# Attention with both heads' values side by side on TensorE and the masses summed on GpSimd

**Profiler page.** How to read it: one execution, slowest core, us unless ns; L and a number is a source line. 1 busy time by engine, 2 the same in 40 slices (tenths; PEclk the granted TensorE clock), 3 DMA queues, 4 the chain that set the end, 5 groups by cost and what they waited for, 6 DMA issues and landing times. The chain is left out here.

```text
span 3239.6 us, 35006 instructions
## 1 busy us (share of the span) xinstructions
PE 2861.2 (88%) x7927; PEld 1224.0 (38%) x7927; DVE 2066.7 (64%) x3308; ACT 1814.5 (56%) x4821; POOL 1377.9 (43%) x1512
## 2 busy tenths in 40 slices
PE   3998887789998789998889989869999999998998
PEld 1323233233334333333433333434344464444433
DVE  7888874788995489888388899463555514113142
ACT  4666643899994799997489999332222220111001
POOL 5777750677772377775077777100111102001010
PEclk9999998999999899999999999989899888999995
DMA  6777750777772477775177777210100010100000
GB/s 200 210 211 211 210 164 23 225 202 211 205 204 78 161 201 211 205 205 166 37 231 211 204 205 211 86 46 1 29 17 16 16 67 13 39 26 29 6 22 10
DMA packets 150183, 406.98 MB, mean 126 GB/s; under 512 B 37335, under 2 KB 45994, under 8 KB 149679
## 3 DMA queue, kind: packets, MB, share of 16 engines
q0 software_dynamic: 106432, 348.28, 37.3%
q1 hardware_dynamic: 42210, 53.84, 5.3%
q10 hardware_dynamic: 1338, 2.62, 0.2%
HBM read 383.27 MB, written 16.75 MB: 123 GB/s over the span
## 5 line engine op out<-in xcount | busy, mean ns | idle before, releaser
L742 POOL DMA_INDIRECT gathered_rows<-node_table,src_i x1328 | 1257.4, 947 | 736.5 <-DMA node_table<-xe 303.9
L1009 PE MATMUL sum_ps<-gathered_rows,one_hot_dst 128*128 128x512 f32 x2656 | 1299.4, 607 | 94.6 <-DVE gathered_rows L771 35.8
L771 DVE SCALAR_TENSOR_TENSOR gathered_rows<-we_ps,weight_neg,gathered_rows 128x512 f32<-128x512 f32 x1328 | 947.7, 746 | 162.6 <-DMA gathered_rows<-node_table,src_i 101.8
L1009 PEld LDWEIGHTS sum_ps<-gathered_rows,one_hot_dst 128*128 128x128 f32 x2656 | 468.7, 190 | 585.3 <-issue 510.5
L784 DVE TENSOR_TENSOR agg<-sum_ps,agg 125x512 f32 x684 | 468.3, 685 | 76.6 <-PEq L1012 70.6
L917 ACT ACTIVATE hT<-iota_src_odd,pair_src_neg 128x1251 bf16<-128x1251 int16 x360 | 478.4, 1329 | 67.9 <-PE mm_ps L1118 67.6
L932 ACT ACTIVATE dst_distance<-iota_dst,dst_neg 128x128 f32<-128x128 f32 x1328 | 512.7, 386 | 0.0
L941 ACT ACTIVATE one_hot_dst<-dst_distance 128x128 f32<-128x128 f32 x1328 | 394.4, 297 | 141.1 <-PE sum_ps L1009 135.4
L1118 PE MATMUL mm_ps<-hT 128*128 128x417 bf16 x1080 | 251.3, 341 | 84.0 <-DVE sums_of_pairs L796 27.9
L1118 PEld LDWEIGHTS mm_ps<-hT 128*128 128x128 bf16 x1080 | 80.9, 97 | 403.7 <-issue 182.0
L1556 ACT ACTIVATE probT<-t_ps 125x250 f32<-125x250 f32 (+3 forms) x176 | 76.0, 432 | 184.6 <-PE t_ps L1497 184.4
(11 more groups left out here) (326 smaller groups left out, 2450.4 us busy)
## 6 DMA issues: line engine op xcount, KB each, us to landing
gathered_rows<-node_table,src_i POOLq DMA_INDIRECT x1328, 3.7
node_table<-xe SPq DMA_DIRECT2D x40, 256.0 KB, 2.0
gine_w<-in_L_gnn_W SPq DMA_DIRECT2D x8, 1024.0 KB, 13.8
moe_w<-in_L_ffn_W SPq DMA_DIRECT2D x16, 512.0 KB, 4.8
pair_sums<-sums_of_pairs SPq DMA_DIRECT2D x1, 3127.5 KB, 8.8
pair_sums_in<-pair_sums SPq DMA_DIRECT2D x1, 3127.5 KB, 11.4
q_and_peak<-qT SPq DMA_DIRECT2D x8, 312.5 KB, 3.3
k_and_one<-kT SPq DMA_DIRECT2D x8, 312.5 KB, 4.4
```

What stands on the lines that cost most here:

```text
L742: gp.indirect_dma_start(out=rowsb[:, s, :], out_offset=None, in_=k.node_table[:, :], in_offset=bass.IndirectOffsetOnAxis(ap=k.src_i[:, COL ...
L771: vec.scalar_tensor_tensor(rowsb[:, s, :], we_ps[:], k.weight_neg[:, COLUMN[t]:COLUMN[t] + 1], rowsb[:, s, :], ALU.mult, ALU.max).then_inc ...
L1009: pe.matmul(sum_ps[g % BANKS][:], hot[:, s, :], rowsb[:, s, :], start=(t == FIRST[g]), stop=(t + 1 == END[g])).then_inc(slot_free, 1)
```

**Old kernel.**

| | us |
|---|---|
| median of 3 runs | 3240.15 (3236.02 to 3242.65) |
| profiled execution, its own time | 3241.73 |
| span of the profile | 3239.6 |
| TensorE busy | 2861.2 (88%) |
| VectorE busy | 2066.7 (64%) |
| ScalarE busy | 1814.5 (56%) |
| GpSimd busy | 1377.9 (43%) |

**Task.**

```python
q = _l2norm(q) * scale * qn_g
k = _l2norm(k) * scale * kn_g
scores = jnp.einsum('bhqd,bhkd->bhqk', q, k) * dh ** (-0.5)
causal = jnp.tril(jnp.ones((n, n), bool))
scores = jnp.where(causal, scores, jnp.finfo(scores.dtype).min)
attn = jax.nn.softmax(scores, axis=-1)
o = jnp.einsum('bhqk,bhkd->bhqd', attn, v)
```

**Modification.** The key units of a stage alternate between the two heads. The value products have 64 columns of values only, head 0's on the array's first 64 columns and head 1's on the last 64, both into one bank. GpSimd adds the exponentials of all key blocks into `mass`, and one product per head with ones turns them into `mass_ps`. One division serves both heads. The chunks go from the last to the first (2, 4, 4 blocks of queries, with 10, 8, 4 key blocks). q and k are staged in two buffers; `probT` has 8 slots instead of 6; the scores have 2 banks of PSUM instead of 3. The peaks are spread by VectorE instead of GpSimd and turned before a stage ends.

```diff
@@ -1338,15 +1338,17 @@
     nc = k.nc
     NCH = len(COLS)
-    STAGES = [(pr, ci) for pr in range(PAIRS) for ci in range(NCH)]
+    STAGES = [(pr, ci) for pr in range(PAIRS) for ci in reversed(range(NCH))]
     NS = len(STAGES)
-    SLOTS, LAG = 6, 2
+    SLOTS, LAG = 8, 2
     AUX = (DH, 0)
     ROWS = (slice(0, DH + 1), slice(0, P))
     HEAD = (slice(0, DH), slice(DH, P))
-    OTHER = (slice(DH, P), slice(0, DH))
 
     def score_units(ci):
 
@@ -1355,7 +1357,7 @@
 
     def key_units(ci):
         b0, nb = COLS[ci]
-        return [(hh, t) for hh in range(2) for t in range(b0 + nb)]
+        return [(hh, t) for t in range(b0 + nb) for hh in range(2)]
 
     SU = [score_units(ci) for _, ci in STAGES]
     KU = [key_units(ci) for _, ci in STAGES]
@@ -1381,46 +1383,47 @@
         return sum(t >= COLS[STAGES[s][1]][0] for hh, t in KU[s][:x])
 
     D0 = [sum(diagonals(r, len(KU[r])) for r in range(s)) for s in range(NS + 1)]
-
-    def keys_done(s, hh):
-
-        return K0[s] + (hh + 1) * len(KU[s]) // 2
+    TURN_AT = [len(KU[s]) - 3 for s in range(NS)]
+    MASS_AT = 3
 
     with ExitStack() as c:
-        qa = k.sbuf("q_and_peak", [P, 2, N], F32, c)
-        ka = k.sbuf("k_and_one", [P, 2, N], F32, c)
+        qa = k.sbuf("q_and_peak", [P, 2, 2, N], F32, c)
+        ka = k.sbuf("k_and_one", [P, 2, 2, N], F32, c)
         probT = k.sbuf("probT", [NP, SLOTS, BANK], F32, c)
         mask = k.sbuf("causal", [NP, NP], F32, c)
         edge = k.sbuf("diagonal_scores", [NP, 2, 4, NP], F32, c)
         parts = k.sbuf("peak_parts", [NP, 2, NB, 4], F32, c)
         peak = k.sbuf("peak", [NP, 2, NB], F32, c)
         spread = k.sbuf("peak_spread", [NP, 2, 4, NP], F32, c)
-        ones = k.sbuf("ones_column", [NP, 1], F32, c)
+        ones = k.sbuf("ones_columns", [NP, DH], F32, c)
         over = k.sbuf("one_over_mass", [P, BANK], F32, c)
-        s_ps = [k.psum(f"s_ps{i}", [P, BANK], F32, c) for i in range(3)]
+        mass = k.sbuf("mass_by_key", [NP, 2, 2, BANK], F32, c)
+        s_ps = [k.psum(f"s_ps{i}", [P, BANK], F32, c) for i in range(2)]
         t_ps = [k.psum(f"t_ps{i}", [P, BANK], F32, c) for i in range(2)]
         o_ps = [k.psum(f"o_ps{i}", [P, BANK], F32, c) for i in range(2)]
         m_ps = k.psum("m_ps", [P, BANK], F32, c)
+        mass_ps = k.psum("mass_ps", [P, BANK], F32, c)
         S = lambda name: k.sem(name, c)
         mask_set, aux_set, ones_set, parts_set = S("mask_set"), S("aux_set"), S("ones_set"), S("parts_set")
         staged = [S("qk_staged0"), S("qk_staged1")]
         scored, s_free, peaked, steps = S("scored"), S("s_free"), S("peaked"), S("attend_steps")
         spread_set, peak_turned, peak_in = S("peak_spread_set"), S("peak_turned"), S("peak_in")
         keyed, exped, cut, weighed, out_set = S("keyed"), S("exped"), S("cut"), S("weighed"), S("out_set")
+        added, massed = S("mass_added"), S("massed")
 
         with nc.Block() as block:
             @block.sync
             def _(sp):
                 for pr in range(PAIRS):
                     for hh in range(2):
-                        if pr:
-                            sp.wait_ge(keyed, keys_done(pr * NCH - 1, hh))
-                        sp.dma_start(qa[HEAD[hh], hh, :], k.qT[HEAD[hh], pr, :]).then_inc(staged[hh], 16)
-                        sp.dma_start(ka[HEAD[hh], hh, :], k.kT[HEAD[hh], pr, :]).then_inc(staged[hh], 16)
+                        if pr >= 2:
+                            sp.wait_ge(keyed, K0[(pr - 1) * NCH])
+                        sp.dma_start(qa[HEAD[hh], pr % 2, hh, :], k.qT[HEAD[hh], pr, :]).then_inc(staged[pr % 2], 16)
+                        sp.dma_start(ka[HEAD[hh], pr % 2, hh, :], k.kT[HEAD[hh], pr, :]).then_inc(staged[pr % 2], 16)
                     if pr == 0:
                         sp.dma_start(k.wo[:], weights(k.a["L0_ffn_Wo"])).then_inc(k.wo_loaded, 16)
-                for hh in range(2):
-                    sp.wait_ge(staged[hh], 32 * PAIRS)
+                for half in range(2):
+                    sp.wait_ge(staged[half], 64 * PAIRS // 2)
 
             @block.gpsimd
             def _(gp):
@@ -1432,34 +1435,36 @@
                 gp.memset(ones[:], 1.0).then_inc(ones_set, 1)
                 gp.wait_ge(ones_set, 1)
                 aux = Chain(gp, aux_set)
-                aux.step(gp.memset(ka[AUX[0]:AUX[0] + 1, 0, :], 1.0))
-                aux.step(gp.memset(qa[0:DH, 1, :], 0.0))
-                aux.step(gp.memset(ka[0:DH, 1, :], 0.0))
-                aux.step(gp.memset(ka[AUX[1]:AUX[1] + 1, 1, :], 1.0))
-
-                def spread_peaks(s, hh):
-                    b0, nb = COLS[STAGES[s][1]]
-                    gp.wait_ge(peaked, 2 * s + hh + 1)
-                    if s:
-                        gp.wait_ge(peak_turned, 2 * (s - 1) + hh + 1)
-                    gp.tensor_tensor(spread[:, hh, 0:nb, :],
-                                     k.ident[0:NP, 0:NP].unsqueeze(1).broadcast_to([NP, nb, NP]),
-                                     peak[:, hh, b0:b0 + nb].unsqueeze(2).broadcast_to([NP, nb, NP]),
-                                     ALU.mult).then_inc(spread_set, 1)
-
-                for hh in range(2):
-                    spread_peaks(0, hh)
+                aux.step(gp.memset(ka[AUX[0]:AUX[0] + 1, :, 0, :], 1.0))
+                aux.step(gp.memset(qa[0:DH, :, 1, :], 0.0))
+                aux.step(gp.memset(ka[0:DH, :, 1, :], 0.0))
+                aux.step(gp.memset(ka[AUX[1]:AUX[1] + 1, :, 1, :], 1.0))
+
+                def add_mass(s, x):
+                    hh, t = KU[s][x]
+                    n = K0[s] + x
+                    first, w = span_of(s, hh, t)
+                    at = (first - COLS[STAGES[s][1]][0]) * NP
+                    into = mass[:, s % 2, hh, at:at + w]
+                    if t == 0:
+                        if s >= 2 and hh == 0:
+                            gp.wait_ge(massed, s - 1)
+                        gp.tensor_copy(into, probT[:, n % SLOTS, 0:w]).then_inc(added, 1)
+                    else:
+                        gp.wait_ge(added, n - 1)
+                        gp.tensor_tensor(into, into, probT[:, n % SLOTS, 0:w], ALU.add).then_inc(added, 1)
+
                 for s in range(NS):
                     for x, (hh, t) in enumerate(KU[s]):
+                        n = K0[s] + x
+                        gp.wait_ge(exped, n + 1)
                         if t >= COLS[STAGES[s][1]][0]:
-                            n = K0[s] + x
-
-                            gp.wait_ge(exped, n + 1)
+
                             part = probT[:, n % SLOTS, 0:NP]
                             gp.affine_select(out=part, in_=part, compare_op=ALU.is_ge, fill=0.0, base=0,
                                              pattern=[[1, NP]], channel_multiplier=-1).then_inc(cut, 1)
-                        if s + 1 < NS and x >= len(KU[s]) - 2:
-                            spread_peaks(s + 1, x - len(KU[s]) + 2)
+                            gp.wait_ge(cut, D0[s] + diagonals(s, x + 1))
+                        add_mass(s, x)
 
             @block.tensor
             def _(pe):
@@ -1467,9 +1472,9 @@
                     pr, ci = STAGES[s]
                     hh, i, kc = SU[s][y]
                     n, w = S0[s] + y, min(4, i + 1 - 4 * kc) * NP
-                    if n >= 3:
-                        pe.wait_ge(s_free, n - 2)
-                    pe.matmul(s_ps[n % 3][0:NP, 0:w], k.qT[HEAD[hh], pr, i * NP:(i + 1) * NP],
+                    if n >= 2:
+                        pe.wait_ge(s_free, n - 1)
+                    pe.matmul(s_ps[n % 2][0:NP, 0:w], k.qT[HEAD[hh], pr, i * NP:(i + 1) * NP],
                               k.kT[HEAD[hh], pr, 4 * kc * NP:4 * kc * NP + w], start=True, stop=True
                               ).then_inc(scored, 1)
 
...
@@ -1490,12 +1495,13 @@
                     first, w = span_of(s, hh, t)
                     if t == 0:
                         pe.wait_ge(peak_in, 2 * s + hh + 1)
-                        if ci == 0:
-                            pe.wait_ge(staged[hh], 32 * (pr + 1))
+                        if s % NCH == 0:
+                            pe.wait_ge(staged[pr % 2], 64 * (pr // 2 + 1))
                     if n >= 2:
                         pe.wait_ge(exped, n - 1)
-                    pe.matmul(t_ps[n % 2][0:NP, 0:w], ka[ROWS[hh], hh, t * NP:(t + 1) * NP],
-                              qa[ROWS[hh], hh, first * NP:first * NP + w], start=True, stop=True).then_inc(keyed, 1)
+                    pe.matmul(t_ps[n % 2][0:NP, 0:w], ka[ROWS[hh], pr % 2, hh, t * NP:(t + 1) * NP],
+                              qa[ROWS[hh], pr % 2, hh, first * NP:first * NP + w], start=True, stop=True
+                              ).then_inc(keyed, 1)
 
                 def values(n):
                     s, x = KEYS[n]
@@ -1503,16 +1509,31 @@
                     b0, nb = COLS[ci]
                     hh, t = KU[s][x]
                     first, w = span_of(s, hh, t)
-                    if t >= b0:
```

(101 more changed lines are left out.)

**Estimate beforehand.** TensorE was taken to bound the attention, 297 of 312 us busy. Terms -46 - 10 + 8 + 22 + 4 + 6 = -16, with perhaps 5 more from VectorE's lighter load, gave about -21 us: 3219 us, range 3192 to 3252.

**Outcome.** New time over old: 1.0112, so slower.

The changed kernel takes 3277.16 us (median of 4 runs, 3272.08 to 3283.39) against 3240.9 us before: 36 us slower, ratio 1.0112 (95% interval 1.0095 to 1.0129). The forecast was 3219 us, range 3192 to 3252, with 0.13 given to slower.

The account below looks back on a forecast made before the run.

Parts of the forecast that it names:

- The halves run side by side: Attention's value products, about 93 us for eight heads: two heads' 64-column halves overlap, so half goes, 46 us.
- the strongest way to slower: Value products: halves on the same rows don't overlap, 46 us stay, about 3265 us; slower in all had chance 0.13.
- A change of the array's shape costs 0.2 us: TensorE in attention: 0.2 us per change of shape, some 27 more changes per head pair, 22 us added.
- Two banks, bursts and the waits on VectorE and GpSimd, "4 us net": Attention: two score buffers instead of three, scores in bursts, short chunks waiting for the peaks' chain and GpSimd; 4 us net added.
- waits at the stage borders: Between attention stages: no wait there any more, together with peak turns in pairs, may give 10 us.
- the last reciprocal: Attention's end: a 3.3 us reciprocal where a short one stood; with more scores ahead at the start, 6 us added.
- sum for the work: Attention: -46 value products, -10 peak turns and border waits, +8 products with ones, +22 changes of shape, in us.
- the 6 us for start and end: Attention's two ends: more scores ahead at the start and a 3.3 us reciprocal at the end, 6 us added.

**Why the prediction was wrong.**

**The main cause.** The change took one of three PSUM banks from the scores and placed their bursts and a 4 us division on the same VectorE. TensorE then waits for VectorE's peak reductions: its score products stood idle for them 19.8 us instead of 2.8, and in all it stood idle 41.1 us of the attention instead of 17.8. More of the attention also runs at TensorE's lower clock of 1.2 GHz, 113 us instead of 44. With the reductions cut to 25 columns the changed kernel took 3236.4 us instead of 3277.2, while the same cut in the kernel before brought nothing (3238.5 against 3240.9). With the third bank given back, and the masses of the short chunk a little later, it took 3249.2 us. Taking the bank away from the kernel before cost 15 us.

**The halves run side by side: right.** The prediction took 46 us off the value products if the two heads' 64-column halves overlap, and named their not overlapping as the strongest way to slower. They overlap: value products of both heads, 250 wide, are followed after 0.57 us, where two in a row took 0.84, and 500 wide after 0.99 us, where two took 1.68. In the middle chunk (four blocks of queries with 8 key blocks), where the clock stayed full, the value products took 6.5 us instead of 11.8, 21 us in four pairs. The kernel was slower for another reason than the one named.

**A change of the array's shape costs 0.2 us: right.** Two key products that follow value halves take 1.04 us instead of 0.84, and the value pair 0.57 instead of 0.42. A pair of 250-wide units without scores takes 1.61 us (from 2415.51 to 2417.12) where four steps of 0.42 us took 1.68. In the two-block chunk the side-by-side values therefore gain next to nothing. The Trainium skill, "TensorEngine Tiling (Array Packing)", section Key Properties, says that a change of the tiling mode drains the engine; the 0.15 to 0.2 us agree with a cost of that kind.

**Two banks, bursts and the waits on VectorE and GpSimd, "4 us net": this step failed.** TensorE's idle in the attention grew by 23 us, and by 29 without the 6 us of waits at the stage borders that went and that the prediction had counted elsewhere: 17 before scores, 5 before peak turns and 4 before value products that wait for GpSimd's masking, 26 us where 4 were allowed, and 4 at the end, which the prediction had priced with the last reciprocal. The prediction saw the two banks and the bursts and sized them by the work of each engine, which had grown no larger: VectorE's busy time in the attention even fell, from 175 to 155 us. But a wait is set by what VectorE is doing when both banks are full. In the chunk with two blocks of queries it was a division of 3.28 + 0.68 us, and TensorE's next scores had 2.73 us of idle before them. Moving the division later in each stage only moved that wait into the beginning of the next one (again 2.73 us); the kernel took 16 us less, but TensorE's idle stayed at 40 us. The same page of the Trainium skill, section PSUM Bottleneck, says that tiling speeds up TensorE but not the evacuation of PSUM; the trace agrees, with 0.67 us for a reduction of 500 columns before and after.

**The clock: left out of the sum altogether.** The trace of the kernel before had both levels in it, 44 us at the lower, and the prediction held that fixed. It went to 113 us. At most half of the 69 us more is lost, 35 us. Put together, and with the clock at this bound: 23 us more of waits and 35 us of clock make 58, the attention grew by 23.7, so TensorE's work shrank by at most about 34 us, an estimate as rough as the clock's. The prediction's sum for the work was -26 us (-46 - 10 + 8 + 22), or -20 with the 6 us for start and end. So what it said of the work held, and the two things it had at 4 us and at nothing took it all back. The remaining 7 us between the two profiled spans (3239.6 and 3270.2) lie outside: the attention began 2.4 us later, and what follows it took 4.5 us longer, which is within what these stretches vary by when nothing in them changes.

**What brought the clock down.** Not the 64-column products by themselves: with narrow reductions the short chunk of the second pair ran at 1.00 with all of them in place, and the kernel before has none and yet has its own falls. Over the profiled attentions the time at the lower clock goes roughly with TensorE's idle, and not by a fixed rule:

| kernel | attention, us | TensorE idle | at the lower clock |
|---|---|---|---|
| before, reductions of 25 columns | 320.5 | 15.0 | 44 |
| before | 325.0 | 17.8 | 44 |
| before, two score banks | 342.3 | 25.8 | 69 |
| changed, reductions of 25 columns | 314.3 | 32.8 | 69 |
| changed, additions of 25 columns | 347.9 | 38.3 | 116 |
| changed, masses and division later | 336.0 | 40.3 | 87 |
| changed | 348.7 | 41.1 | 113 |

Whether it falls at a given place also varies. These are the short chunks (four blocks of queries with 4 key blocks) of the first, second and third head pair in the changed kernel, with length, busy time of PE, PEld, DVE, ACT and POOL, and the granted clock:

```profile
2366.30:2388.80 22.50, 18.09 (x66) 6.98 (x64) 9.77 (x21) 4.19 (x10) 7.75 (x19) 0.92 0.00 0
2446.00:2473.70 27.70, 23.29 (x66) 8.47 (x64) 10.13 (x21) 4.19 (x10) 8.12 (x20) 0.69 0.00 0
2532.00:2560.40 28.40, 23.99 (x67) 8.77 (x65) 9.40 (x21) 4.13 (x10) 7.70 (x18) 0.64 0.00 1
```

All three have the same waits. At the entry of the second one TensorE's products have idle of only 0.80, 0.77 and 0.19 us before them, and then four key records take 2.86 us:

```profile
2445.45 0.64 PE L1513 MATMUL o_ps<-probT,v_ones_v 125*64 125x250 f32 x4 [0.80 <-POOL probT L1464]
...
2449.77 1.68 PE L1477 MATMUL s_ps<-kT,qT 64*125 64x500 f32 x4 [0.77 <-DVE peak_parts L1597]
...
2451.64 1.06 PE L1477 MATMUL s_ps<-kT,qT 64*125 64x125 f32 x4 [0.19 <-DVE peak_parts L1597]
...
2453.00 2.86 PE L1502 MATMUL t_ps<-q_and_peak,k_and_one 65*125 65x375 f32 x4
```

In the pair before, after pauses of 0.79, 0.77 and 0.19 us in the same places, the same four records took 1.53 us, at full clock; there it fell only later, after an idle of 2.59 us before a peak turn. With reductions of 25 columns the kernel before, too, had one short chunk of 28.7 us at a clock of 0.70 beside one of 21.0 us at 1.00, with no wait of its products on the reductions. So short waits are enough for a fall, but they do not settle it; what else does is not known.

The Trainium skill, "TensorE: Matmul & The Clock Gate", section "A second HAM failure mode: psum-queue depth-cycling", tells of a kernel whose small pauses between groups of products made the clock swing between its two levels; this trace agrees in the two levels and the small pauses, and the first pair shows that the same pauses can also pass without a fall.

**GpSimd: of small weight.** With its additions cut to 25 columns the kernel took 3264.4 us, 13 us less, but only 0.8 us of that is seen in the attention of the profiled execution.

**What stays open.** Even with narrow reductions the changed kernel only equals the one before (3236.4 against 3239.6 us): 69 us of its attention are still at the lower clock, and score products still stand idle 12.5 us for the reductions. How much of that is the division, how much the burst of the scores and how much the order of the chunks was not taken apart. Nor was a kernel run in which the third bank and short reductions come together, or one in which the peaks are spread by GpSimd again. The kernel with the third bank also has the masses of the short chunk later, and moving masses and division in all chunks brought 16 us by itself, so the bank's own share of the 28 us is open. The split of the loss into wait and clock is an estimate from the clock records, not a measurement.

**What to carry to other kernels.**

Before a PSUM bank is traded for something else, look at what the engine that empties it does in the worst moment, not at its busy share: here one bank of three was worth 15 us in the old kernel and, with the masses moved a little, 28 us in the new one. Count as well the waits at the new place of everything that moved: the peaks' spread, now on VectorE, stands for 10 us of idle in four places, where it was 5 us on GpSimd before. Where TensorE is the bound and its clock has two levels in the trace, a change that puts small waits between its products is to be priced twice, once as wait and once, as a chance and not a certainty, as clock over the stretch that follows. Work taken off TensorE by packing is only gained where the products are long against the changes of shape: with 500-wide units the value products took 5.2 us less of a stage of 30.6, with 250-wide units a pair gained 0.07 us of 1.68. And before a stage's gain is multiplied by the number of stages, take out the work that only moved to another one: 2.3 of the middle chunk's 6.3 us were scores that other chunks now compute.

**What the runs showed of the hardware.**

TensorE's clock fell at two of three places with the same short pauses (0.8, 0.77 and 0.19 us, one soon after the other) and not at the third, and it stayed down for up to 20 us at a time, and for 37 us at the attention's start. In the profiled executions 44 us of the attention were at the lower level before, 69 us with one bank less, 113 us after the change. Two products with the same rows and different halves of the columns overlap as well as those with different rows: four records of 250 columns are followed after 0.57 us. The peak turns (one column each, in different halves) gained the same way: two of 500 columns in 1.00 us. An addition of 500 float32 columns on GpSimd took 1.28 us on the mean where a multiplication of the same size took 1.02 us before; the reason was not looked for.
